# One block for three stages, with early scores, early loads and biases moved off TensorE

**Profile.** The page is one execution under the profiler, slowest core; times in us unless marked ns, Lnnn a source line. Parts: engine busy times, 40 slices in busy tenths (PEclk is TensorE's granted clock), DMA queues, the critical chain, the costliest instruction groups (busy, mean ns, idle before and its releaser), DMA issues. The chain is left out here.

```text
span 2594.0 us, 36216 instructions; the slowest of 8 cores (2576.3 to 2594.0 us)
## 1 busy us (share of the span) xinstructions
PE 2412.5 (93%) x11664; PEld 1104.2 (43%) x11664; DVE 1098.9 (42%) x1413; ACT 841.5 (32%) x1443; POOL 575.2 (22%) x504
## 2 busy tenths in 40 slices
PE   5999999997999999999978787989999889999996
PEld 2344444442444444444424444434444334444442
DVE  1101200006999999999947675211111312111123
ACT  0000100001888888888855554000000100000012
POOL 1232243435223333333325455000000000000000
PEclk9999999997999999999988898999999999999998
DMA  8945777654355555555577779952222878222247
GB/s 271 285 148 189 243 217 222 198 180 107 107 167 168 173 168 170 171 171 167 175 217 266 259 260 290 299 165 73 73 74 73 267 239 288 73 73 74 74 154 268
DMA packets 176808, 470.62 MB, mean 181 GB/s; under 512 B 15698, under 2 KB 24050, under 8 KB 163442
## 3 DMA queue, kind: packets, MB, share of 16 engines
q1 hardware_dynamic: 170868, 426.36, 53.3%
q10 hardware_dynamic: 5760, 41.95, 4.3%
HBM read 359.17 MB, written 100.68 MB: 177 GB/s over the span
## 5 line engine op out<-in xcount | busy, mean ns | idle before, releaser
L493 DVE TENSOR_REDUCE racc<-sS 128x1 f32<-128x1024 f32 x512 | 615.4, 1223 | 45.6 <-PE sS L29 30.1
L537 ACT ACTIVATE probs<-rb 128x512 bf16<-128x512 f32 x1024 | 543.8, 597 | 74.2 <-PE rb L29 72.6
L29 PE MATMUL of<-xt,wo_bf 128*128 128x512 bf16 x2048 | 518.6, 381 | 10.5 <-DMA xt<-wbb_d 9.3
L29 PE MATMUL pp<-OT,w_bf 128*128 128x512 bf16 x1536 | 358.3, 386 | 37.5 <-DVE w_bf L212 37.5
L29 PE MATMUL rb<-qe,kTa 128*128 128x512 bf16 x1024 | 320.1, 380 | 14.4 <-ACT probs L537 10.9
L29 PE MATMUL sS<-kTa,qm 128*128 128x512 bf16 x1024 | 311.4, 387 | 13.6 <-DVE racc L493 6.5
L29 PE MATMUL of<-xt,xr 128*128 128x512 bf16 x1024 | 294.7, 382 | 17.6 <-DMA xt<-wbb_d 16.5
L29 PEld LDWEIGHTS of<-xt,wo_bf 128*128 128x128 bf16 x2048 | 200.8, 98 | 255.1 <-issue 18.7
L29 PE MATMUL a<-probs,V 128*128 128x512 bf16 x1024 | 299.0, 379 | 0.2 <-ACT probs L537 0.2
L29 PE MATMUL of<-xt,x2t 128*128 128x512 bf16 x1024 | 291.7, 383 | 3.3 <-DVE xn L939 2.3
L1014 ACT ACTIVATE small<-small,epsc 128x1 f32<-128x1 f32 x16 | 4.7, 295 | 892.8 <-DVE small L946 881.7
(11 more groups left out here) (91 smaller groups left out, 1525.9 us busy)
## 6 DMA issues: line engine op xcount, KB each, us to landing
xstg<-xrot SPq DMA_DIRECT2D x96, 1024.0 KB, 6.8
xt<-wbb_d SPq DMA_DIRECT2D x160, 512.0 KB, 3.8
wf<-wbT SPq DMA_DIRECT2D x256, 256.0 KB, 3.2
wbb_d<-wb SPq DMA_DIRECT2D x128, 256.0 KB, 3.4
xt<-xrow SPq DMA_DIRECT2D x16, 2048.0 KB, 11.0
x2r_d<-xr SPq DMA_DIRECT2D x16, 1024.0 KB, 14.2
x2T_d<-x2t SPq DMA_DIRECT2D x16, 1024.0 KB, 15.5
out<-xt ACTq DMA_DIRECT2D x16, 1024.0 KB, 9.2
```

The lines of the kernel that those rows point to most:

```text
L29: return pe.matmul(o, l, r, start=st, stop=sp, skip_group_check=True)
L493: dve.reduce_max(a[:, c:c + 1], S[i % 2][:], AX.X, negate=True).then_inc(s_sr, 1)
L537: act.activation(probs[s % 6][:, k * 512:k * 512 + 512], R[r % NE][:], AF.Exp).then_inc(s_exp, 1)
```

**Starting point.**

| | before |
|---|---|
| three runs, us | 2817.92, 2634.89, 2587.35 (median 2634.89) |
| profiled execution, us | 2595.55 |
| its span, slowest core, us | 2594.0 |
| TensorE busy | 2412.5 us, 93%, 11664 matmuls |
| VectorE, ScalarE, GpSimd busy | 1098.9, 841.5, 575.2 us |
| 600 to 680 us | TensorE busy 64.00 of 80, granted clock 0.83 |
| 1540 to 1600 us (projection) | TensorE busy 47.87 of 60, DMA 0.86, 279 GB/s |
| 1670 to 1700 us (turn to the FFN) | TensorE busy 24.76 of 30, DMA 1.00, 302 GB/s |
| 1800 to 2500 us (FFN) | TensorE busy 680.51 of 700, DMA 0.42, 133 GB/s |

**Computes.**

```python
def _L0_attn_ref(x, Wqk_w, Wqk_b, Wv_w, Wv_b, Wo_w, Wo_b):     # H=8, E=64, HEAD_DIM=512
    qk = (x @ Wqk_w.T + Wqk_b).reshape(b, n, H, E, 2)
    q, k = ...; v = (x @ Wv_w.T + Wv_b)...
    attn = jax.nn.softmax(einsum('bhqd,bhkd->bhqk', q, k), -1) / HEAD_DIM ** 0.5
    return einsum('bhsl,bhlv->bhsv', attn, v)... @ Wo_w.T + Wo_b
def _L0_ffn_ref(x, W_base, b_base, W_router, A_stack, B_stack):  # 8 experts, rank 16, top 2
    topk_p, topk_i = jax.lax.top_k(softmax(x @ W_router.T), 2)
    combine = ...                                # the two, normalised to a sum of 1
    h = einsum('nd,erd->ner', x, A_stack) * combine[..., None]
    return x @ W_base.T + b_base + einsum('ner,eor->no', h, B_stack) * 2.0
x = _layernorm(x + _L0_attn_ref(x, ...))         # x: (4, 4096, 4096) f32
x = _layernorm(x + _L0_ffn_ref(x, ...))
```

**Patch.** The three blocks become one, over one arena of SBUF with fixed offsets. 18 of the first scores, and their maxima, are put between the matmuls of the last V step, two more follow it. In attention's last heads the loads of the projection's first two x tiles, of Wo's bias and of the router's weights are issued. Wo's bias is no longer a fifth matmul: GpSimd adds it to the x tile in f32. The residual goes to DRAM without b_base (no GpSimd copy), and VectorE adds b_base to the PSUM bank at each FFN eviction, from two small buffers. x2t has three buffers instead of two, and x2 of tiles 13 to 15 stays in SBUF and is not written to DRAM. The weight ring of the FFN has six slots instead of eight, and tiles enter the FFN in the order of TILE at the steps of FIRST. The constants are loaded behind the first x and weight loads.

```diff
+    def tensor_early(pe, g):                       # called in each of the last V step's 8 groups
+        if g >= 2:
+            for i in range(3 * (g - 2), 3 * (g - 2) + 3):
+                score(pe, i)
...
+    def prefetch(sp, u):                           # SyncE, in attention's unit u
+        if u == 27:
+            ...
+            load_xo(sp, 0)
+        if u == 29:
+            ...
+            load_xo(sp, 1)
+        if u == 31:
+            ...
+            sp.dma_start(boB, K["c_boB"].ap()).then_inc(d_bo, 16)
+            sp.wait_ge(K["a_rb"], ring(16 * 30 - 1, 1) + 1)
+            for n in range(4):
+                wait_pos(sp, s_arc, n)
+                sp.dma_start(chunks(arst, 8), ar_r[:, 8 * n:8 * n + 8, :]).then_inc(d_ar, 16)
...
+    def bias(pool, t):
+        d_xo.wait(pool, t)
+        ...
+        for q in range(4):
+            cols = slice(q * 1024, q * 1024 + 1024)
+            pool.tensor_tensor(xt[t % 3][:, cols], xt[t % 3][:, cols], boB[:, cols], ALU.add
+                               ).then_inc(s_xb, 1)
...
+    def gpsimd(pool):
+        for n in range(4):
+            pool.wait_ge(d_ar, 16 * n + 16)
+            pool.tensor_copy(ar_bf[:, n * 1088:n * 1088 + 1088], arst).then_inc(s_arc, 1)
+        for t in range(2):
+            bias(pool, t)
+        pool.wait_ge(s_xb, 8)
+        K["a_divide"](pool, NU - 1)
+        ...
+        for t in range(2, NT):
+            bias(pool, t)
-                    mm(pe, po[n % 3][:], K["ones2"][:], bo2[:, c * 512:c * 512 + 512],
-                       False, True).then_inc(s_po, 1)
...
-    FIRST = [0, 0, 2, 3, 9, 10, 11, 12]            # by pairs of tiles
-    NR = 8
+TILE = [0, 1, 2, 15, 14, 13, 3, 4, 5, 6, 7, 8, 9, 10, 11, 12]
+KEPT = (3, 4, 5)
+FIRST = [0, 0, 0, 1, 1, 2, 3, 3, 9, 9, 9, 10, 10, 11, 12, 12]
+NR = 6
...
-    x2t = [sb("x2t%d" % i, [128, D], BF16) for i in range(2)]
+    x2t = [slot(O_KTA, 6), slot(O_KTA, 7), slot(O_X, 2)]
...
                 dve.wait_ge(s_pf, n + 1)
+                dve.tensor_tensor(pf[j], pf[j], bBc[s % 2], ALU.add).then_inc(f_b, 1)
...
+                dve.wait_ge(f_b, n + 1)
-                dve.tensor_tensor(r, pf[t][:], r, ALU.add).then_inc(f_r, 1)
+                dve.tensor_tensor(r, pf[j], r, ALU.add).then_inc(f_r, 1)
                 dve.wait_ge(f_r, n + 1)
                 dve.bn_stats(...).then_inc(f_st, 1)
```

More of the change, by code:

```diff
@@ new lines, in vector @@
+    def vector(dve, before_last):
+        for w in range(16):
+            d_w.wait(dve, w)
+            dst, g = (w1, w2)[w % 2], w // 2
+            dve.tensor_copy(dst[:, g * 2048:g * 2048 + 2048], vstg[w % 6]).then_inc(s_wc, 1)
+        for dc in range(32):
+            d_wv.wait(dve, dc)
+            dve.wait_ge(s_mm, 24 + dc // 4 + 1)
+            dve.tensor_copy(w2[:, dc * 512:dc * 512 + 512], wstg[dc % 2]).then_inc(s_wc, 1)
+        dve.wait_ge(s_wc, 48)
+        dve.wait_ge(d_b, 16)
+        done = 28
+        for i in range(4, len(STEPS)):
+            kind, tok = STEPS[i]
+            first = 4 if kind == "KV" else 0
+            if i == len(STEPS) - 1:
+                before_last(dve)
+            for o in range(4):
+                if o < 3:
+                    dve.wait_ge(s_po, done + first + o + 1)
+                else:
+                    dve.wait_ge(s_mm, 8 * i + 8)
+                dst = V.rearrange("p (kc hp b x) -> p kc hp b x", kc=32, hp=4, b=3
+                                  )[:, tok // 128 + o, :, 0:3:2, :]
+                src, b = (t.rearrange("p (hp b x) -> p hp b x", hp=4, b=2) for t in (bank[4 + o], bvb))
+                dve.tensor_tensor(dst, src, b, ALU.add).then_inc(s_evv, 1)
+            done += first + 3
@@ new lines, in scalar @@
+    def scalar(act):
+        done = 0
+        act.wait_ge(d_c, 16 * len(K["const_loads"]))
+        for i in range(len(STEPS)):
+            kind, tok = STEPS[i]
+            for o in range(8 if kind == "KQ" else 4 if kind == "KV" else 0):
+                m = o % 4
+                if o < 7:
+                    act.wait_ge(s_po, done + o + 1)
+                else:
+                    act.wait_ge(s_mm, 8 * i + 8)
+                if o < 4:
+                    dst, b = kT[:, m * NK + tok:m * NK + tok + 512], K["bk_sb"]
+                else:
+                    dst, b = qT[:, m * T + tok:m * T + tok + 512], K["bq_sb"]
+                act.activation(dst, bank[o], AF.Identity, bias=b[:, m:m + 1]).then_inc(s_eva, 1)
+            done += 3 if kind == "V" else 7
@@ new lines, in stage_qkv, with ring, ring_turn @@
+    K.update(q_dc=d_c, q_wc=s_wc, q_xc=s_xc, q_mm=s_mm, q_eva=s_eva, q_evv=s_evv)
+    return sync, gpsimd, tensor, vector, scalar
+NS = 512
+NU = 32
+NE = 3
+def ring(s, k):
+    return 2 * s + k + 1 + min(NU - 1, (s + 2) // 16)
+def ring_turn(u):
+    return 33 * u - 4 if u else 0
+def stage_attn(nc, K):
+    B, bank, id16 = K["bf"], K["bank"], K["id16"]
+    kT, V, qT, OT, wo_bf = B(O_WO, 4 * NK), B(O_V, 32 * 768), B(O_QT, 4 * T), B(O_OT, 4 * T), B(O_WO, 4 * D)
+    kTa = B(O_KTA, 8 * NK)
+    kTf = K["f32"](O_KTA, 4 * NK)
+    probs = [B(O_X + i * 1024, 1024) for i in range(6)]
+    wf = [K["f32"](O_X + 6144 + i * 1024, 512) for i in range(2)]
+    wb = [B(O_X + 8192 + i * 1024, 1024) for i in range(2)]
+    asb, sums = K["f32"](O_X + 10240, 512), K["f32"](O_X + 11264, 512)
+    qm = [B(O_RING + i * 512, 512) for i in range(2)]
+    qe = [B(O_RING + 1024 + i * 512, 512) for i in range(2)]
+    mcol = [B(O_MC + i * 260, 260) for i in range(2)]
+    racc = K["f32"](O_MC + 520, 8)
+    S = [K["psum"](i * 1024, 1024) for i in range(2)]
+    R = bank[4:7]
+    A = bank[7]
@@ new lines, in sync_early, with sync, load_wf, store_wb @@
+    def sync_early(sp, j):
+        if j == 0:
+            sp.wait_ge(K["q_wc"], 48)
+            load_q(sp, qm, d_qm, 0)
+            load_k(sp, 0)
+        if j == 1:
+            load_q(sp, qm, d_qm, 1)
+            load_q(sp, qe, d_qe, 0)
+            load_k(sp, 1)
+        if j in (2, 3):
+            load_k(sp, j)
+    def sync(sp):
+        def load_wf(n):
+            wait_pos(sp, s_wc, n - 1)
+            if n < 32:
+                src = K["woT"].ap()[(n // 8) * 128:(n // 8) * 128 + 128, (n % 8) * 512:(n % 8) * 512 + 512]
+            else:
+                c, dc = (n - 32) // 32, n % 32
+                src = K["wbT"].ap()[dc * 128:dc * 128 + 128, c * 512:c * 512 + 512]
+            sp.dma_start(wf[n % 2], src).then_inc(d_wf.sem(n), 16)
+        def store_wb(m):
+            sp.wait_ge(s_wc, 32 + 2 * m + 2)
+            sp.dma_start(K["wbb_d"].ap()[m // 16, :, (m % 16) * 1024:(m % 16) * 1024 + 1024],
+                         wb[m % 2]).then_inc(d_wb.sem(m), 16)
+        for h in range(4, 8):
+            load_k(sp, h)
+        sp.wait_ge(K["q_xc"], 96)
+        for u in range(NU):
+            if u + 1 < NU:
+                if u > 0:
+                    sp.wait_ge(s_rb, ring(16 * u - 1, 1) + 1)
+                load_q(sp, qe, d_qe, u + 1)
+            if u + 2 < NU:
+                sp.wait_ge(s_sf, 16 * u + 16)
+                load_q(sp, qm, d_qm, u + 2)
+            for n in range(9 * u, 9 * u + 9):
+                load_wf(n)
+                if n >= 35 and n % 2:
+                    store_wb((n - 35) // 2)
+            K["o_prefetch"](sp, u)
+        store_wb(127)
@@ new lines, in divide @@
+    def divide(pool, u):
+        qg, h = u // 8, u % 8
+        b, hp = (h % 2) * 64, h // 2
+        pool.wait_ge(s_sum, 2 * u + 2)
+        pool.wait_ge(s_wc, min(288, 9 * u + 15))
+        pool.tensor_tensor(OT[b:b + 64, hp * T + qg * 512:hp * T + qg * 512 + 512],
+                           asb[b:b + 64, :], sums[b:b + 64, :], ALU.mult).then_inc(s_ot, 1)
+    def gpsimd(pool):
+        pool.wait_ge(K["q_xc"], 96)
+        pool.wait_ge(K["q_mm"], 96)
+        for h in range(4, 8):
+            pool.memset(kTf[64:128, h * (NK // 2):h * (NK // 2) + NK // 2], ONES2).then_inc(s_one, 1)
+        pool.wait_ge(s_one, 8)
+        for h in range(8):
+            d_k.wait(pool, h)
+        for n in range(288):
+            d_wf.wait(pool, n)
+            if n < 32:
+                pool.tensor_copy(wo_bf[:, n * 512:n * 512 + 512], wf[n % 2]).then_inc(s_wc, 1)
+            else:
+                m = (n - 32) // 2
+                if n % 2 == 0:
+                    d_wb.wait(pool, m - 2)
+                pool.tensor_copy(wb[m % 2][:, (n % 2) * 512:(n % 2) * 512 + 512], wf[n % 2]
+                                 ).then_inc(s_wc, 1)
+            if n >= 14 and (n - 14) % 9 == 0:
+                divide(pool, (n - 14) // 9)
+                pool.wait_ge(s_ot, (n - 14) // 9 + 1)
@@ new lines, in score @@
+    def score(pe, i):
+        u, m = i // 16, i % 16
+        h, qc = u % 8, m // 4
+        if i == 0:
+            pe.wait_ge(K["q_eva"], 48)
+        wait_pos(pe, s_sr, i - 1)
+        if m == 0:
+            d_qm.wait(pe, u)
+            if u == 0:
+                pe.wait_ge(s_zero, 6)
+                pe.wait_ge(K["q_dc"], 16 * len(K["const_loads"]))
```

(242 more changed lines are left out.)

1288 lines of the change are left out of this document (460 added, 828 removed).

**Estimate beforehand.** TensorE, busy 93% of the span, was taken to carry the kernel, gaining only from idle stretches. Terms -18 - 3 - 30 - 7 + 60 gave about 0 from 2590 us; a slightly shorter drain left 2585 us, range 2525 to 2630.

**Effect.** Run time went up by 3.0%.

| | before | changed |
|---|---|---|
| all runs, us | 2817.92, 2634.89, 2587.35, 2591.98 | 2661.57, 2670.39, 2939.99, 2666.94 |
| median, us | 2613.43 | 2668.66 |
| profiled execution, us | 2595.55 | 2661.57 |
| TensorE busy | 2412.5 us, 93% | 2415.2 us, 91% |
| VectorE busy | 1098.9 us | 1186.5 us |

The changed kernel takes 1.0296 times the time of the kernel before (95% interval 1.025 to 1.0342): slower by 3%, outside the predicted range.

The account below looks back on a forecast made before the run.

Parts of the forecast that it names:

- four places: Idle stretches of TensorE: V to attention -18 us, first load -3, output projection -30, turn to the FFN -7.
- 60 us lost in the FFN: FFN evictions: third VectorE operation idles TensorE at 19 borders, about 70 us, some 10 overlapped by waits for weights.
- The strongest way to the other side: FFN borders absorb VectorE's third operation, costing TensorE nearly nothing: about 2530 us; no chance of its own given.
- I take 30 us off: Output projection: third x2t buffer removes a wait, bias matmuls go, start slightly later; 30 us less in all.
- the projection also starts a little later: Output projection's start: bias and router loads come one after another; no separate size given.
- And the bias matmuls go: Output projection: its 128 bias matmuls disappear, counted within the 30 us gain without a separate figure.
- 18 us were forecast: Last V matmul to steady attention: 18 scores move inside the last V step, about 18 us of 34 go.
- forecast 3: Kernel start: constants no longer precede the first load, 3 us gained.
- forecast 7 net: Turn to the FFN: three kept tiles shorten loads by 10 us, fewer weight buffers give 3 back.
- a slightly shorter drain: Kernel end: shorter drain, given no size of its own, leaves 2585 us after a sum of about 0 from 2590.

**Why the prediction was wrong.**

The forecast was 2585 us, no change, as a balance of about 60 us gained in four places and 60 us lost in the FFN. The loss was right and most of the gains were not: the projection, from which 30 us were to go, took 4.4 us more.

**The main cause of the slowdown: a third VectorE operation between a tile's last matmul and its bank's release.** The changed kernel takes 1.0296 times the time before (1.025 to 1.0342). With the bias add moved ahead of the step, onto the residual in SBUF, it takes 0.9988 (0.997 to 1.0006); without it 1.0004 (0.9968 to 1.0039); and the kernel before with one such operation added, and nothing else, takes 1.0252 (1.0221 to 1.0283). TensorE waited 62.5 us for these releases, and 7.3 us with the add moved; the FFN took 991.5 us and 919.9. The other parts of the change, together, neither gain nor lose anything clear of noise.

**The size of that loss was forecast well.** The prediction took 2.16 us for one tile's eviction, 3.2 us of idle time at a border with eight tiles, about 70 us over 19 borders and 60 net of overlap with waits for weights. Measured: 2.19 us; 3.6 us lost at one such border, by the starts of its matmuls; the FFN 66.5 us longer, 59.4 without the matmuls that only changed stage, and 71.6 us longer than with the add moved. The overlap was real as well: with the stalls gone, waits for weights rose from 2.4 to 19.9 us. The strongest way to the other side that was named, that TensorE would hardly notice the operation at the end of a step, did not happen.

**The step that failed most: "I take 30 us off" the projection.** It took 324.2 us for 319.8 before, and 11.5 us more once the 33 matmuls that left this stage are counted. Two things are behind it. First, "the projection also starts a little later" was given no figure: TensorE stood for 36.6 us, where before it stood for 4.0 and 7.0, as GpSimd, which now adds the bias that VectorE must wait for, first has four router loads and casts to do one after another, until 1353 us, with attention over at 1317. With these loads moved among attention's last casts the wait was 9.5 us shorter (medians of eight cores, 34.9 and 25.3 us) and the stage took 319.2 us. Second, a tile, 15.9 us before, was to take about as long as VectorE (13 us) or DMA (14 us) is busy with it, and it did not get shorter: from the first tile's normalisation to the last's it was 237.4 us before and 234.8 after. As the trace reads, the tile's time is the length of a loop: VectorE's adds and statistics, ScalarE's normalisation (3.80 us and four small operations), its copy of the transposed part behind it, the router's matmuls, the next pieces. No run changed the order on ScalarE, so the loop is read from the trace and not shown by an experiment; what a run did show is that the amount of TensorE's work does not set it (below). The third buffer for the transposed x2 took away a wait for the store, which had come three times, 21.6 us in 200; in the same 200 us ScalarE's copy had waited 23 times, 57.0 us, for TensorE's transposes, and that wait stayed (63.9 us in the changed kernel).

**"And the bias matmuls go" was worth nothing.** With a fifth matmul back in each piece the stage took 323.7 us for 324.2, although 128 x 0.216 = 27.6 us of work at full clock are in it. Without them TensorE is granted 0.81 of its clock in the late tiles and with them 0.91. Behind waits of 3.4 to 3.5 us the 16 router matmuls of a tile took 2.36 us where the clock was at 2.4 GHz and 4.48 us where it was at 1.2 GHz; on one core the tiles then came every 14.8 to 16.1 us and every 16.9 to 17.2 us. The cores of the changed kernel fall into the slower pace at different tiles, and the stage takes them from 319.5 to 335.8 us; with the fifth matmul tiles came mostly every 15.0 or 16.5 us on all cores, much as before. So the matmuls that were removed had stood in idle time, and what is left runs partly slower. The Trainium skill, TensorE: Matmul & The Clock Gate, Part 1, puts it as "the default state is throttled, and activity releases the throttle"; by that a stretch with gaps is granted less clock when work is taken out of it, and the 0.81 and 0.91 agree.

**From V to attention 18 us were forecast and 7.5 came** (62.2 to 54.7 us from the last V step to the first scores by keys). The sum counted the scores at TensorE's pace. It left out that their K has to be moved first, which can begin only once the last V step has (a wait of 6.9 us, with four matmuls in 1.86 us behind it that take 1.02 us elsewhere), and that three scores in a row have two buffers (1.05 us in every group). With all 20 scores behind the V step, and the moves still in it, the stretch took 63.6 us: there GpSimd's fills of K's buffers, which delay its casts of x, cost 6.1 to 14.3 us.

**Small terms.** The first matmul starts 6.3 us earlier, forecast 3. At the turn to the FFN, forecast 7 net, waits for weights in the first 110 us from FFN step 1 on fell from 8.1 us (median of six cores) to none, and stayed at 0 to 0.7 us with the bias add moved and 0 to 4.0 us with it left out, so it was not the stalls that covered them; this term held. The sum itself came to 2592 us, and "a slightly shorter drain", which took it to 2585, had no reason: from TensorE's last matmul to the end it was 18.5 us before and 19.3 after. What stays open: whether the projection would gain the full 25 us if its bias were ready in time, as the run meant to tell removed only 9.5 us of the wait; and what decides when a core falls into the pace of 17 us.

**What to carry to other kernels.**

An operation between the last matmul into a bank and the bank's release is multiplied by all banks that end together, even if its engine is idle most of the time; put what doesn't need the result (here the bias) ahead of it, where it was free. Before a stage gets less work or another buffer, follow one iteration around its loop of waits, and count every row of them: 27.6 us of matmuls taken out of a stretch that waits brought nothing that could be measured, and lowered its granted clock from 0.91 to 0.81. A new producer for a stage's first tile has its own queue in front of it, and needs to be timed from that queue, not from its own duration.

**What the runs showed of the hardware.**

VectorE's operations of 0.68 us start 0.61 us apart when the second doesn't need the first, and 0.79 us apart when it waits for the first's semaphore: 1859.76 to 1860.55 and 1860.55 to 1861.34 are such pairs, 1861.34 to 1861.95 is not. The Trainium skill, VectorE: DVE Perf Modes, "The DRAIN you can't avoid", says that with its copies "the semaphore costs nothing extra here"; here the two differ, and for this kernel the measurement decides: 0.18 us for each dependent pair, so the third operation cost 0.78 us (2.19 - 1.41) for 0.68 of work.

The bias add in SBUF, on a bf16 residual and an f32 bias, ran eight times in 4.89 us, 0.60 us apart, no slower than the same add out of PSUM.

TensorE's clock does not follow from the length of the last wait alone: on one core the same 16 router matmuls, behind waits of 3.47 and 3.41 us, ran in 2.36 us at a granted clock of 1.00 and in 4.48 us at 0.50.
